# A graph layer and a mixture of experts on one core: own rows loaded transposed, a bias written by ScalarE, one chunk moved

### What is the reference?

```python
# x: 10000 x 512, 10000 edges sorted by dst (few at high dst, many at low dst), 8 experts of 64
xn  = layernorm(x)
agg = segment_sum(xn[src], dst) / maximum(deg, 1)
x1  = x + relu(concatenate([xn, agg]) @ w_gnn)          # 1024 -> 512
x2  = layernorm(x1)
gate = top-2 of softmax(x2 @ Wr + br), else 0           # 8 per row
hid = relu(x2 @ W1 + b1) * gate (per expert)            # 512 -> 8 * 64
out = x1 + hid @ W2 + gate @ b2                         # 512 -> 512
```

### What was edited?

The host also hands over x transposed. Each tile's own rows are loaded in that layout, four tiles ahead, and split as they are; they are neither normalized nor transposed on the chip. The mean is dealt with in the setup, by taking the column mean of the first half of w_gnn off it; the deviation is applied by ScalarE, which scales the own product in its PSUM bank before the aggregate's product is added to it. ScalarE writes b1 into the hidden bank, and the matmuls add to it. The last of the four chunks of the second layer stands behind x2's transpositions.

```diff
+            def load_xt(k, c):
+                n = rows_of(k, c)
+                sync.dma_start(xt_in[:, c % 4, :, 0:n],
+                               xt[:, bass.ds(node_tile(k, c) * P, n)].rearrange("(a p) n -> p a n", p=P)
+                               ).then_inc(s_xt[c % 4], 16)
...
+                        wait_apart(sync, (s_xtlo, u + 1))
+                        load_xt(k, c + 4)
... (ScalarE, weights' high parts)
+                if hi is wg_hi and c < KC:
+                    act.wait_ge(s_wc, c + 1)
                 act.activation(hi[:, c, :], w_stage[:, at, :], ACT.Copy).then_inc(s_whi, 1)
... (ScalarE, a period)
+                if cur:
+                    if isinstance(k, int) and c == 0:
+                        act.wait_ge(s_opened, 1)
+                    at_least(act, s_hg, u)
+                    act.activation(h_ps[:, :], b1_b[:, :], ACT.Copy).then_inc(s_biased, 1)
...
+                if nx1:
+                    act.wait_ge(s_zk, u + 2)
+                    act.activation(z_ps[(c + 1) % 2][:, :], z_ps[(c + 1) % 2][:, :], ACT.Copy,
+                                   scale=scale[:, (c + 1) % 4, 0:1]).then_inc(s_zs, 1)
                 if nx2:
-                    act.wait_ge(s_xt, v + 1)
-
-                    act.activation(xt_hi[:, :, :], t13_ps[:, :].rearrange("p (c n) -> p c n", c=KC), ACT.Copy).then_inc(s_xthi, 1)
+                    act.wait_ge(s_xt[(c + 2) % 4], 16 * (uses(k, c + 2, 4) + 1))
+                    act.activation(xt_hi[:, :, :], xt_in[:, (c + 2) % 4, :, :], ACT.Copy).then_inc(s_xthi, 1)
...
-                    act.activation(xn[:, :], x_in[:, (c + 3) % 4, :], ACT.Identity, bias=shift[:, 0:1],
-                                   scale=scale[:, 0:1]).then_inc(s_xn, 1)
... (TensorE, setup, between the histogram's first and second block)
+                    if b == 0 and c == c1:
+                        pe.wait_ge(s_wg[0], 16)
+                        pe.wait_ge(s_const, 11)
+                        for a in range(KC):
+                            last = nc.tensor.matmul(z_ps[0][:, :], ones[:, :], w_stage[:, a, :],
+                                                    start=a == 0, stop=a == KC - 1)
+                        last.then_inc(s_wmean, 1)
... (TensorE, a period)
+                    pe.wait_ge(s_zs, u + 1)
                     product of the aggregate
...
-                    product(y_ps, ht_hi, ht_lo, w2_hi, w2_lo, 0, False, True).then_inc(s_y, 1)
+                    product(y_ps, ht_hi, ht_lo, w2_hi, w2_lo, 0, False, True, chunks=range(KC - 1))
                 if cur:
                     pe.wait_ge(s_xn2, u + 1)
                     at_least(pe, s_x2lo, u)
                     transpose_rows(t2_ps, xn2[:, :]).then_inc(s_x2t, 1)
+                if prev:
+                    product(y_ps, ht_hi, ht_lo, w2_hi, w2_lo, 0, False, True, chunks=range(KC - 1, KC)).then_inc(s_y, 1)
                 if nx2:
-                    pe.wait_ge(s_xn, v + 1)
-                    at_least(pe, s_htlo, u)
-                    at_least(pe, s_xtlo, v)
-                    transpose_rows(t13_ps, xn[:, :]).then_inc(s_xt, 1)
...
-                    at_least(pe, s_hg, u)
-                    nc.tensor.matmul(h_ps[:, :], ones2[:, :], b1_rows[:, :], start=True, stop=False)
+                    pe.wait_ge(s_biased, u + 1)
                     hidden(x2t_hi, w1_hi, 0, 2)
... (VectorE, setup, behind the second block of one-hots; the steps that split b1 are gone)
+                if c0 == blocks[1][0]:
+                    dve.wait_ge(s_wmean, 1)
+                    for a in range(KC):
+                        dve.scalar_tensor_tensor(w_stage[:, a, :], z_ps[0][:, :], -1.0 / D, w_stage[:, a, :],
+                                                 op0=ALU.mult, op1=ALU.add).then_inc(s_wc, 1)
```

More of the change, by code:

```diff
@@ L36, in uses, with moe_gnn_kernel @@
     return UNROLL // slots * k + c // slots
-def moe_gnn_kernel(nc, x, edges, dst, w_gnn, w_router, b_router, w1, b1, w2, b2, out):
+def moe_gnn_kernel(nc, x, xt, edges, dst, w_gnn, w_router, b_router, w1, b1, w2, b2, out):
     N, D = x.shape
@@ L87, in moe_gnn_kernel @@
         b2_rows = sb("b2_rows", [P, D], F32R)
[L88 to L91, removed]
+        b1_b = sb("b1_b", [P, H])
         ones2 = sb("ones2", [P, P], F32R)
@@ L138, in moe_gnn_kernel @@
         weight = sb("weight", [P, LANES])
-        scale = sb("scale", [P, LANES])
+        scale = sb("scale", [P, 4, LANES])
         shift = sb("shift", [P, LANES])
-        xn = sb("xn", [P, D])
+        xt_in = sb("xt_in", [P, 4, KC, P])
         xt_hi = sb("xt_hi", [P, KC, P], F32R)
@@ L220, in moe_gnn_kernel @@
         s_norm = sem("norm_steps")
-        s_xn = sem("xn_ready")
         s_xn2 = sem("xn2_ready")
-        s_xt = sem("x_transposed")
+        s_xt = [sem(f"xt_loaded{p}") for p in range(4)]
+        s_zk = sem("own_multiplied")
+        s_zs = sem("own_scaled")
+        s_wmean = sem("weight_means")
+        s_wc = sem("weights_centred")
         s_xthi = sem("xt_hi_ready")
@@ L248, in moe_gnn_kernel @@
         s_h = sem("hidden_done")
+        s_opened = sem("hidden_bank_opened")
+        s_biased = sem("biases_in_psum")
         s_hg = sem("hidden_gated")
@@ L370, in load_edges @@
                                ).then_inc(s_rdeg[c % 4], 16)
-            sync.wait_ge(s_zero, 1)
+            sync.wait_ge(s_zero, 2)
             for t in range(4):
                 load_x(0, t)
+            for t in range(4):
+                load_xt(0, t)
             sync.dma_start(w_stage[:, KC:2 * KC, :], wg_v[:, KC:2 * KC, :]).then_inc(s_wg[1], 16)
@@ L531, in _ @@
                 act.dma_start(b2_stage[i * X:(i + 1) * X, :], b2[:, :]).then_inc(s_small, 16)
-            for i in range(2):
-                act.dma_start(b1_stage[i:i + 1, :], b1.rearrange("(p c) -> p c", p=1)).then_inc(s_small, 16)
+            act.dma_start(b1_b[:, :], b1.unsqueeze(0).broadcast_to((P, H))).then_inc(s_small, 16)
             chunks = [(wg_hi, c, c, s_wg[c // KC]) for c in range(2 * KC)]
@@ L552, in guess_rstd, with item_rows, item_hi, second @@
                 act.activation(guess[:, lanes], ln_v[:, lanes], ACT.Exp, scale=-0.5).then_inc(s_guess, 1)
-            def item_rows(n, slot, a, first):
+            def item_rows(n, slot, a, first, at):
                 at_least(act, s_mlo, buffer_free(n, first))
                 act.activation(msg[:, a, :], raw[:, slot, a, :], ACT.Identity, bias=shift[:, 1 + a:2 + a],
-                               scale=scale[:, 1 + a:2 + a]).then_inc(s_msg, 1)
-            def item_hi(n, slot, a, first):
+                               scale=scale[:, at, 1 + a:2 + a]).then_inc(s_msg, 1)
+            def item_hi(n, slot, a, first, at):
                 at_least(act, s_sum, buffer_free(n, first))
                 act.activation(msg_hi[:, a, :], raw[:, slot, a, :], ACT.Identity, bias=shift[:, 1 + a:2 + a],
[L564 to L570, removed]
+                               scale=scale[:, at, 1 + a:2 + a]).then_inc(s_mhi, 1)
+            def second(n, slot, at):
+                item_rows(n, slot, 1, False, at)
+                item_hi(n, slot, 1, False, at)
+            def trip(v, slot, at):
                 def run(n):
@@ L575, in run @@
                     for a in range(ITEMS):
-                        item_rows(n + a, slot, a, False)
-                        item_hi(n + a, slot, a, False)
+                        item_rows(n + a, slot, a, False, at)
+                        item_hi(n + a, slot, a, False, at)
                 return run
@@ L591, in period @@
                     act.activation(gt_rows[0:3 * X, :], r_ps[0:3 * X, 256:256 + P], ACT.Copy).then_inc(s_gtc, 1)
+                if cur:
[3 more added lines that the diff above has]
+                    act.activation(h_ps[:, :], b1_b[:, :], ACT.Copy).then_inc(s_biased, 1)
                 if nx2:
                     with act.If(items > 1):
-                        second_item(act, v, c + 2, further, lambda n: second(n, c % 2))
+                        second_item(act, v, c + 2, further, lambda n: second(n, c % 2, (c + 2) % 4))
                 if cur:
@@ L604, in period @@
                 if nx2:
-                    more_trips(act, v, items, further, (trips,), (trips,), trip(v, 2), lambda j, n: trip(v, 3)(n))
+                    more_trips(act, v, items, further, (trips,), (trips,), trip(v, 2, (c + 2) % 4),
+                               lambda j, n: trip(v, 3, (c + 2) % 4)(n))
                 if cur:
@@ L628, in period @@
                     act.wait_ge(s_es, t * EDGE_STEPS + EDGE_STEPS)
-                    at_least(act, s_xt, w)
-                    act.activation(xn[:, :], x_in[:, (c + 3) % 4, :], ACT.Identity, bias=shift[:, 0:1],
-                                   scale=scale[:, 0:1]).then_inc(s_xn, 1)
-                    item_rows(n, (c + 3) % 2, 0, True)
-                    item_hi(n, (c + 3) % 2, 0, True)
-            act.wait_ge(s_small, 16 * 7)
+                    item_rows(n, (c + 3) % 2, 0, True, (c + 3) % 4)
```

(55 more changed lines are left out.)

### What does the profiler show before the change?

How to read it: one execution, slowest core, us unless ns; L and a number is a source line. 1 busy time by engine, 2 the same in 40 slices (tenths; PEclk the granted TensorE clock), 3 DMA queues, 4 the chain that set the end, 5 groups by cost and what they waited for, 6 DMA issues and landing times.

```text
span 1313.3 us, 28551 instructions
## 1 busy us (share of the span) xinstructions
PE 1208.3 (92%) x6699; PEld 1009.3 (77%) x6700; DVE 949.9 (72%) x3417; ACT 598.2 (46%) x1294; POOL 349.4 (27%) x336
## 2 busy tenths in 40 slices
PE   3299999999999999999999999999999999887557
PEld 2178888888888888888888888888888888776445
DVE  9777777777777777777777777777777777666433
ACT  2354444444444444444444444445555554545421
POOL 7532112211221122112211222122322222333420
PEclk9999999999999999999999999999999999887759
DMA  4323222222232223222222222222222222221100
GB/s 131 91 72 95 73 76 69 93 73 74 69 92 72 76 69 93 72 75 69 93 74 74 69 93 69 78 69 77 78 84 70 69 77 70 79 75 50 44 29 25
DMA packets 73015, 97.75 MB, mean 74 GB/s; under 512 B 29463, under 2 KB 39654, under 8 KB 72880
## 3 DMA queue, kind: packets, MB, share of 16 engines
q1 hardware_dynamic: 58120, 50.80, 14.0%
q0 software_dynamic: 14176, 45.64, 11.2%
q10 hardware_dynamic: 584, 0.07, 0.0%
HBM read 75.95 MB, written 20.60 MB: 74 GB/s over the span
## 4 chain that ended last, share of the span: by engine, by line
PE 87%; DVE 5%; ACT 3%; issue 2%; POOL 1%; DMA 1%; POOLq 0%; ACTq 0%; DVEq 0%; SPq 0%
PE h_ps L744 18%; PE z_ps L664 11%; PE z_ps L662 11%; PE z_ps L663 11%; PE t_ps L685 8%; PE y_ps L663 5%; PE y_ps L664 5%; PE y_ps L662 5%; PE r_ps L738 5%; PE m_ps L674 4%; PE h_ps L755 2%; PE y_ps L717 1%; ACT msg_hi L563 1%; DVE in_node L793 1%; POOL msg_lo L477 1%
## 5 line engine op out<-in xcount | busy, mean ns | idle before, releaser
L477 POOL TENSOR_TENSOR msg_lo<-msg,msg_hi 128x512 f16<-128x512 f32 x116 | 134.5, 1161 | 828.8 <-ACT msg_hi L563 828.6
L447 POOL DMA_INDIRECT in_node<-in_x,edge x158 | 159.2, 1008 | 40.4 <-issue 33.7
L662 PE MATMUL z_ps<-wg_hi,xt_hi 128*128 128x512 f32 x316 | 132.0, 418 | 0.2 <-issue 0.2
L867 DVE BATCH_NORM_STATS2 stat_e<-in_node 128x6 f32<-128x512 f32 x174 | 111.9, 683 | 23.3 <-DMA in_node<-in_x,edge_further 15.5
L664 PE MATMUL z_ps<-wg_hi,mt_lo 128*128 128x512 f32 x316 | 125.6, 398 | 0.0
L664 PE MATMUL z_ps<-wg_hi,xt_lo 128*128 128x512 f32 x316 | 125.4, 397 | 0.0
L663 PE MATMUL z_ps<-wg_lo,xt_hi 128*128 128x512 f32 x316 | 125.4, 397 | 0.0
L662 PE MATMUL z_ps<-wg_hi,mt_hi 128*128 128x512 f32 x316 | 124.8, 395 | 0.5 <-issue 0.5
L663 PE MATMUL y_ps<-w_lo,ht_hi 128*128 128x512 f32 x316 | 125.1, 396 | 0.0
L664 PE MATMUL y_ps<-w_hi,ht_lo 128*128 128x512 f32 x316 | 125.0, 396 | 0.0
L663 PE MATMUL z_ps<-wg_lo,mt_hi 128*128 128x512 f32 x316 | 124.7, 395 | 0.0
(11 more groups left out here) (158 smaller groups left out, 2875.8 us busy)
## 6 DMA issues: line engine op xcount, KB each, us to landing
x_in<-in_x SPq DMA_DIRECT2D x78, 256.0 KB, 2.6
out<-o_sb SPq DMA_DIRECT2D x78, 256.0 KB, 2.0
rdeg<-deg_rows SPq DMA_DIRECT2D x79, 64.5 KB, 2.9
in_node<-in_x,edge POOLq DMA_INDIRECT x158, 3.9
w_stage<-in_w_gnn SPq DMA_DIRECT2D x2, 1024.0 KB, 8.1
w_stage<-in_w SPq DMA_DIRECT2D x2, 1024.0 KB, 5.1
edge<-edge_list SPq DMA_DIRECT2D x79, 2.0 KB, 1.8
in_node<-in_x,edge_further POOLq DMA_INDIRECT x16, 3.5
```

The source lines that it names most:

```text
L447: pool.indirect_dma_start(out=raw[:, slot, a, :], out_offset=None, in_=x[:, :], in_offset=bass.IndirectOffsetOnAxis(ap=edges[:, a, 0:1], a ...
L477: pool.tensor_tensor(msg_lo[:, a, :], msg[:, a, :], msg_hi[:, a, :], op=ALU.subtract).then_inc(s_mlo, 1)
L662: nc.tensor.matmul(bank[:, :], hi[:, c, :], w_hi[:, w_from + c, :], start=start and c == 0, stop=False)
L867: dve.bn_stats(stat_e[:, a, :], raw[:, slot, a, :]).then_inc(s_es, 1)
```

### How long did it take before?

| what | value |
|---|---|
| median of three runs | 1316.65 us (1314.07 to 1317.25) |
| the profiled execution | 1314.92 us |
| its span | 1313.3 us |
| TensorE busy | 1208.3 us (92%) |
| VectorE busy | 949.9 us (72%) |
| ScalarE busy | 598.2 us (46%) |
| GpSimd busy | 349.4 us (27%) |
| share of TensorE in the chain that ended last | 87% |
| TensorE busy from 80 to 1080 us | 1000 us of 1000 |
| TensorE busy from 1080 to 1200 us | 107.03 us of 120 |
| TensorE busy from 1200 to 1280 us | 46.55 us of 80 |
| TensorE idle, waiting for GpSimd's low message parts | 47.3 us in 16 waits |
| TensorE idle, waiting for the first own rows | 25.8 us, once |

### What did the forecast say?

The prediction took TensorE to bound the steady part. Its sum was 1316.65 - 49 (periods) + 5 (late operands) + 6 (setup) + 1 (heavy tiles) = about 1280 us, range 1268 to 1298.

### What happened to the run time?

New time over old: 0.9855, so faster.

The changed kernel took 1296.28 us (median of 4 runs, 1292.78 to 1303.7), the kernel before 1316.95 us (4 runs): the ratio is 0.9855, with a 95% interval of 0.9808 to 0.9902. That is 20.7 us less, where 37 were forecast; the forecast's range ended at 1298 us. The profiled execution is the fastest of the four, 1292.78 us; its span is 22.1 us under that of before.

What follows compares the result with a forecast made beforehand.

Steps and rivals of the forecast that it cites:

- TensorE bounds the steady part: One tile's period on TensorE, 14.58 us, has no gap; what leaves its order leaves the time unless another engine's result is late.
- The own transpositions' 0.43 us: On TensorE, eight transpositions take 0.87 us; the half for the own rows, 0.43 us a period, goes.
- the bias matmul frees 0.23 us: First layer on TensorE: the bias matmul holds 0.31 us, of which 0.23 us a period was counted as saved.
- The allowance of 0.07 us a period for the late output addition and low part: VectorE's output addition waits for the moved chunk and delays x2's low part: 0.07 us a period, 5 us lost.
- The slack of x2's normalized rows: Rows end 1.23 us ahead of use; with x2's transpositions 0.70 us earlier, 0.5 us stays.
- The count of 74 equal periods: About 74 of the 79 periods are dense, each saving 0.66 us: 49 us together.
- The setup, 6 us: First weights averaged and centred before GpSimd's splits: 7 us later, less 1 us for scaling leaving ScalarE's first tile.
- The heavy tiles, 1 us: In the last tiles GpSimd sets the pace; ScalarE gets two more PSUM writes for one pass less: 1 us lost.

### Why was the prediction right in direction and too large in size?

1280 us was forecast, 37 us less than before, from 0.66 us in each of 74 periods, less 0.07 us a period for late operands; 1296.28 us was measured, 20.7 us less. That lies 1.7 us inside the end of the forecast's range. A period is one tile's turn in TensorE's order; an item is 128 of the tile's edges. Each transposed operand is split into a high part, made by ScalarE, and a low part, made by VectorE; the router's products of x2, and the first layer's, come right behind x2's transpositions, the high part first.

The main cause of the measured gain: TensorE's period is 0.51 us shorter for the 56 tiles with one item of edges (14.59 to 14.08 us), 28.3 us in all, less 4.6 us of longer setup and first period and 1.3 us in the 15 tiles with two items. It comes from two parts together: the four own transpositions leave TensorE, and the moved chunk of the second layer takes their place as cover while ScalarE makes x2's high part. These two parts without the third, the bias as a matmul again, took 1297.44 us, as good as the whole change (ratio 0.9856 against 0.9855). With the chunk put back alone the gain was 0.18% (ratio 0.9982); with the own rows' path alone there was none (1.0014). No run moved the chunk in the kernel before and left the rest; its trace leaves the chunk little to cover there, as its weight loads wait for the high part only 1.9 us in 2 waits.

Point by point:

- That TensorE bounds the steady part and that what leaves its order leaves the time, unless another engine's result comes too late: the frame was right, and the exception decided. The own transpositions' 0.43 us was counted as gone with them. They also covered ScalarE's high part: taken out alone, they left the router 1.29 us behind x2's transpositions, as before, with 24.6 us in 57 waits for the high part, 0.43 us each, and a one-item period of 14.61 us. Only with 0.70 us of the second layer moved into that place did their time come free. The forecast counted that move as a cost alone; that the term came out all the same is luck as far as the forecast goes, as it did not see the cover.
- That the bias matmul frees 0.23 us: the size was right where no wait for x2's low part stands in its place. With the chunk in its old place, the one-item period took 14.61 us with the matmul and 14.35 without. In the changed order it brought 0.05 us only: with the bias put back as a matmul the period was 14.13 us against 14.08, and the kernel took 1297.44 us against 1296.28, as the matmul fills a wait for x2's low part.
- The allowance of 0.07 us a period for the late output addition and low part: this term was mis-sized, though the forecast named the place. VectorE's order holds the low part behind the output addition, and that behind the moved chunk. With the low part taken first, the one-item period was 13.90 us: the wait cost 0.18 us a period, 10 us in 56. It is the same loss as that of the bias term, seen from the other side, and not to be added to it.
- The slack of x2's normalized rows, 1.23 us, of which 0.5 us should stay: the step that failed outright. It was read from a one-item period. Two-item periods had 0.76 us; the chunk took 0.70, and the bias write, a 0.52 us step in ScalarE's order ahead of the second item's passes, took more than the rest. With the write moved behind x2's rows, two-item periods fell from 15.10 to 14.57 us. The write costs as much without the chunk's move, so its place counts more than the slack that the chunk took: with the chunk put back and the write left, two-item periods took 15.08 us, and with the chunk put back and the bias as a matmul 14.60. (In the first of these two the delay reaches TensorE through VectorE's low part, 6.8 us in 15 waits.) The forecast knew of the write, and charged it only to the heavy tiles.
- The count of 74 equal periods: 56 and 15, of which the 15 gained nothing. At the forecast's 0.59 us net they should have brought 8.9 us and lost 1.3: of the 17 us that the periods fell short in all, 10 are theirs.
- The setup, 6 us: 4.35 us to the first aggregate product and 0.27 in the first period; the mechanism (averaging on TensorE, centring on VectorE, GpSimd's splits and gathers behind them) is what the trace shows, the splits 7.4 us later.
- The heavy tiles, 1 us: measured 0.1.

With both orders mended, VectorE's low part first and ScalarE's bias write behind x2's rows, the kernel took 1278.33 us, ratio 0.9728, with periods 0.69 and 0.56 us under those before. So the matmul time that the forecast counted was there; two engines' orders, not TensorE's work, held 18 us of it back.

Left open: what keeps two-item periods 0.13 us short of the one-item gain with both orders mended (the Newton step described below still takes 0.64 us there, and the weight loads still wait 11.8 us in 24 waits for x2's rows, but no run took that step away), and why the changed kernel's four runs spread over 1292.78 to 1303.7 us (the slowest also has the lowest mean granted clock, 0.947 against 0.952 to 0.953, which may be cause or effect).

### What carries over to other kernels?

Where one engine looks full, ask of each instruction taken from it what it was hiding: read the distance between the fixed points around it (here x2's transpositions and the router), not only its duration. When a producer is moved later, look at every other engine's order for what stands behind its consumer, and read slack from the tightest kind of period, not the commonest. And where matmuls overlap, search the weight loads for the wait that the matmul row does not show.

### What did the runs show of the hardware?

The first Newton step on x2's variance, a step of VectorE on one column, took 0.16 us in 58 of the 79 periods of the kernel before. In the 21 others it started during GpSimd's subtraction of 128x512, took 0.63 to 0.81 us, and ended within 0.03 us of that subtraction. The changed kernel has the same 58 and 21, and so has the one with the bias written later; in one two-item period of each kernel the step took 0.63, 0.88 and 0.64 us, and ended as the subtraction did: at 1008.89 against 1008.88 in the kernel before, 1017.21 against 1017.19 in the changed one, 1013.17 against 1013.14 with the bias written later. The step's tensor inputs both lie in SBUF. The Trainium skill, "GPSIMD Engine Reference", section Key points, says that GpSimd shares its SBUF interfaces with VectorE, with contention for VectorE's instructions that have two inputs there; the trace agrees, in three kernels. An addition of VectorE on 128x512 with one input in PSUM took 0.69 us whether it started during such a subtraction (74 times in the kernel before) or not (5 times). No run took GpSimd's pass away to isolate it; the comparison is between periods of one trace.

In the setup a cast of 1x8 on VectorE, with one input, took 1.24 us in the changed kernel, where GpSimd was still splitting weights, and 0.15 us in the kernel before, where the splits were over.

Two passes of ScalarE a period into PSUM are short (the bias 0.58 us, the scaling of the own product 0.66 us); what the bias write cost the kernel came from its place in ScalarE's order.
